# Target attention on eight cores: an extra pair of banks for layer 1 at the start, fewer and longer softmax groups, a ring of keys

## The edit

The softmax groups become 16, 12, 12, 8, 8, 4 and 4 pairs (seven, before nine), with 20 buffers for layer 2's output (before 12). The keys live in a ring of 40 pairs, and a load waits until the pair whose place it takes has been pooled. Eight named steps pool two pairs. Layer 1 of pair 2 goes into two banks of the second tensor, so that pairs 3 and up use the two buffers shifted by one. ScalarE casts layer 2's weights, VectorE writes the weights of pair 3 ahead of the bias half, and the matmuls of L907 are seven, before nine.

```diff
--- before.py
+++ after.py
@@ -31,7 +31,7 @@
 LEAST_DENOMINATOR = 1e-12
 
 
-GROUPS = (8, 8, 8, 8, 8, 8, 8, 4, 4)
+GROUPS = (16, 12, 12, 8, 8, 4, 4)
 
 SPREAD_BY_PE = 2
 
@@ -51,6 +51,7 @@
 LAG_MASKED = 5
 LAG_SOFTMAX = 7
 LAG_POOL = 12
+TWO_POOLED = (29, 32, 35, 38, 51, 53, 55, 57)
 
 
 POOLED_BY_ACT = 6
@@ -62,14 +63,15 @@
 
 WARM_HEAD = 8
 WARM_GAP = 2
-WARM_SPREAD = 9
+WARM_SPREAD = 7
 
 WEIGHT_BUFS = 3
 LAYER1_BUFS = 2
 LAYER2_BUFS = 3
 HIDDEN1_BUFS = 3
 SPLIT1_BUFS = 4
-HIDDEN2_BUFS = 12
+HIDDEN2_BUFS = 20
+KEY_BUFS = 40
 SPREAD_BUFS = 2
 
 SPREAD_PARTS = 4
@@ -78,7 +80,7 @@
 FIRST_CHUNKS = 5
 
 
-CHUNKS_BEFORE_SPREADS = 11
+CHUNKS_BEFORE_SPREADS = 13
 CHUNKS_PER_SPREAD = 2
 
 
@@ -112,7 +114,7 @@
         g = GROUP_OF[p]
         if g < FIRST_BY_PE - 1:
             soonest = max([GROUP_LAST[g] + LAG_POOL, *POOL_STEP.values()])
-            at_once = 1 if soonest < N_PAIRS else 2
+            at_once = 2 if soonest in TWO_POOLED or soonest >= N_PAIRS else 1
             full = sum(step == soonest for step in POOL_STEP.values()) >= at_once
             POOL_STEP[p] = soonest + full
     LAST_SPREAD = [p for p in POOLED_BY_DVE if GROUP_OF[p] == FIRST_BY_PE - 1]
@@ -121,6 +123,7 @@
     LATE_SOFTMAX_STEP = N_PAIRS + 1
 
     HIGH_STEP = {p: p + LAG_SPLIT1 for p in (0,)}
+    SPARE_PAIR = LAYER1_BUFS
 
     SPLIT_AT_ONCE = N_PAIRS - 4
 
@@ -132,6 +135,7 @@
     STEPS = N_PAIRS + LAG_LAYER2
     DVE_STEPS = WHOLE[0] + LAG_SPLIT1
     assert max(POOL_STEP.values()) < DVE_STEPS
+    assert KEY_BUFS in CHUNK_START and N_PAIRS - KEY_BUFS < FIRST_PAIR_BY_PE - POOLED_BY_ACT
 
     EARLY_PAIRS = GROUP_START[FIRST_BY_PE - 1]
     PRODUCT_PAIR = GROUP_START[-1]
@@ -170,7 +174,7 @@
         biases = sb("biases", [P, HALVES, n_users])
 
 
-        keys = sb("keys", [P, N_PAIRS, W])
+        keys = sb("keys", [P, KEY_BUFS, W])
         key_weights = sb("key_weights", [P, H1])
         user_weights = sb("user_weights", [P, WEIGHT_BUFS, 2, H1])
         hidden1 = sb("hidden1", [P, HIDDEN1_BUFS, HALVES, W])
@@ -276,6 +280,18 @@
 
             return [g for g in range(FIRST_BY_PE) if GROUP_LAST[g] + lag == t]
 
+        def layer1_bank(pair, h):
+
+            if pair == SPARE_PAIR:
+                return second_ps[:, LAYER2_BUFS - 1 + h]
+            return layer1_ps[:, (pair - (pair > SPARE_PAIR)) % LAYER1_BUFS, h]
+
+        def last_in_bank(pair):
+
+            if pair <= SPARE_PAIR:
+                return -1
+            return pair - LAYER1_BUFS - (pair - LAYER1_BUFS <= SPARE_PAIR)
+
         def wait_high1(eng, pair):
 
             of_dve = sum(p <= pair for p in HIGH_STEP)
@@ -350,7 +366,9 @@
         def _(sp):
             def load_keys(c):
                 a, b = CHUNK_START[c], CHUNK_START[c] + CHUNKS[c]
-                sp.dma_start(keys[:, a:b].rearrange("p a b -> p (a b)"), keys_t[:, a * W:b * W]
+                slot = a % KEY_BUFS
+                wait(sp, pooled_done, b - KEY_BUFS)
+                sp.dma_start(keys[:, slot:slot + CHUNKS[c]].rearrange("p a b -> p (a b)"), keys_t[:, a * W:b * W]
                              ).then_inc(keys_loaded[c], 16)
 
             mask_of = mask.rearrange("a (s n) -> (a s) n", s=2)
@@ -437,7 +455,7 @@
 
                 wait_spread(pool, pair)
                 nc.gpsimd.tensor_tensor(spread_of(pair), spread_of(pair),
-                                        keys[:, pair].rearrange("p (s n) -> p s n", s=2), ALU.mult
+                                        keys[:, pair % KEY_BUFS].rearrange("p (s n) -> p s n", s=2), ALU.mult
                                         ).then_inc(products_done, 1)
 
             pool.wait_ge(selectors_ready, QUADRANTS * LATE_ROWS)
@@ -463,8 +481,12 @@
                                  ACT.Identity, bias=b1_sb[:, 0:1]).then_inc(bias_by_act, 1)
             act.wait_ge(bias_by_act, 1)
 
+            def split_high_w2():
+                act.wait_ge(second_loaded, 16)
+                nc.scalar.copy(w2_high[:], w2_sb).then_inc(w2_high_ready, 1)
+
             def hidden_layer1(pair):
-                b, ps = pair % HIDDEN1_BUFS, pair % LAYER1_BUFS
+                b = pair % HIDDEN1_BUFS
 
                 act.wait_ge(layer1_done, pair + 1)
                 if pair == 1:
@@ -475,7 +497,7 @@
                 for h in range(HALVES if pair > 0 else 1):
                     for s in range(2):
                         user = 2 * pair + s
-                        last = nc.scalar.activation(hidden1[:, b, h, users(s)], layer1_ps[:, ps, h, users(s)],
+                        last = nc.scalar.activation(hidden1[:, b, h, users(s)], layer1_bank(pair, h)[:, users(s)],
                                                     ACT.Relu, bias=biases[:, h, user:user + 1])
                 last.then_inc(hidden1_done, 1)
 
@@ -488,7 +510,8 @@
 
             def hidden_layer2(pair):
 
-                act.wait_ge(scores_done, GROUP_OF[pair - HIDDEN2_BUFS] + 1)
+                if pair >= HIDDEN2_BUFS:
+                    act.wait_ge(scores_done, GROUP_OF[pair - HIDDEN2_BUFS] + 1)
                 if pair in WHOLE:
                     for s in range(2):
                         act.wait_ge(last_layer2_done, s + 1)
@@ -532,6 +555,8 @@
                         high1(pair)
                 for g in groups_at(t, LAG_SOFTMAX):
                     exponentials(g)
+                if t == LAG_SPLIT1:
+                    split_high_w2()
                 for pair in pairs_at(t, LAG_HIDDEN1):
                     hidden_layer1(pair)
                 for pair in pairs_at(t, LAG_HIDDEN1):
@@ -578,10 +603,8 @@
                                                    biases[:, 1, s:s + 1], 0.0, ALU.add, ALU.max)
                 last.then_inc(first_hidden1_by_dve, 1)
 
-            def split_w2():
+            def split_low_w2():
                 dve.wait_ge(second_loaded, 16)
-                nc.vector.tensor_copy(w2_high[:], w2_sb).then_inc(w2_high_ready, 1)
-
                 dve.wait_ge(w2_high_ready, 1)
                 nc.vector.tensor_tensor(w2_low[:], w2_sb, w2_high[:].bitcast(F32), ALU.subtract
                                         ).then_inc(w2_low_ready, 1)
@@ -681,7 +704,7 @@
                     weights_of_keys = [late_row(2 * pair + s, N_KEYS) for s in range(2)]
                 for s in range(2):
                     last = nc.vector.scalar_tensor_tensor(
-                        out=weights_of_keys[s], in0=keys[:, pair, users(s)], scalar=1.0,
+                        out=weights_of_keys[s], in0=keys[:, pair % KEY_BUFS, users(s)], scalar=1.0,
                         in1=weights_of_keys[s], op0=ALU.mult, op1=ALU.mult,
                         accum_out=pooled[:, 2 * pair + s:2 * pair + s + 1])
                 last.then_inc(pooled_done, 1)
@@ -690,7 +713,7 @@
 
                 dve.wait_ge(spread_done, 2 * (PRODUCT_PAIR + 2 - FIRST_PAIR_BY_PE))
                 of_users = second_ps[:, 0:2, 0:N_KEYS]
-                nc.vector.tensor_tensor(of_users, keys[:, PRODUCT_PAIR].rearrange("p (s n) -> p s n", s=2), of_users,
+                nc.vector.tensor_tensor(of_users, keys[:, PRODUCT_PAIR % KEY_BUFS].rearrange("p (s n) -> p s n", s=2), of_users,
                                         ALU.mult).then_inc(late_product_done, 1)
 
             def normalise(g):
@@ -706,12 +729,12 @@
 
             for t in range(DVE_STEPS):
                 for pair in pairs_at(t, 0):
-                    weights(pair)
+                    if pair != LAG_SPLIT1:
+                        weights(pair)
                 if t == 2:
+                    weights(LAG_SPLIT1)
                     last_bias_half()
                     last_half_of_first_pair()
-                if t == LAG_SPLIT1:
-                    split_w2()
                 if t == GROUPS[0]:
                     find_masked_score()
                 for g in groups_at(t, LAG_SOFTMAX):
@@ -719,6 +742,8 @@
                     find_top(g)
                 for pair in due(HIGH_STEP, t):
                     high1(pair)
+                if t == LAG_SPLIT1:
+                    split_low_w2()
                 for pair in pairs_at(t, LAG_HIDDEN2):
                     if pair not in HIDDEN2_BY_ACT:
                         hidden_layer2(pair)
@@ -782,19 +807,19 @@
                                      start=False, stop=True).then_inc(bias_product_done, 1)
 
             def layer1(pair):
-                b, ps = pair % WEIGHT_BUFS, pair % LAYER1_BUFS
+                b = pair % WEIGHT_BUFS
                 if pair in CHUNK_START:
 
                     pe.wait_ge(keys_loaded[CHUNK_START.index(pair)], 16)
 
                 pe.wait_ge(weights_ready, pair + 1)
-                wait(pe, hidden1_done, pair - LAYER1_BUFS + 1)
-                if pair == LAYER1_BUFS:
+                wait(pe, hidden1_done, last_in_bank(pair) + 1)
+                if last_in_bank(pair) == 0:
                     pe.wait_ge(first_hidden1_by_dve, 1)
                 for h in range(HALVES):
                     for s in range(2):
```

(4 more changed lines are left out.)

## The program it belongs to

```python
q = query[:, None, :]                               # 1024 users, 200 keys each, D = 128
qe = broadcast_to(q, keys.shape)
att_in = concatenate([qe, keys, qe - keys, qe * keys], axis=-1)
h = relu(att_in @ W1 + b1)                          # 512 -> 256, float32
h = relu(h @ W2 + b2)                               # 256 -> 128
scores = (h @ W3 + b3)[..., 0]                      # 200 scores of each user
scores = where(mask > 0, scores, -10000.0)
probs = softmax(scores, axis=-1) * (mask > 0)
denom = probs.sum(axis=-1, keepdims=True)
probs = where(denom > 0, probs / maximum(denom, 1e-12), 0)
user_interest = einsum('bn,bnd->bd', probs, keys)   # 1024 x 128
```

## Where the time went without the edit

| | before |
|---|---|
| time, median of 3 runs | 189.79 us (189.71 to 189.99) |
| time of the profiled execution, and its span | 189.77 us, 187.9 us |
| busy: TensorE, VectorE, ScalarE | 182.5, 169.7, 166.8 us |
| chain that ended last: TensorE, DMA, VectorE | 94%, 3%, 1% |
| in it: layer 1 (L796), layer 2 (L815), scores (L842), L907 | 47%, 37%, 7%, 1% |
| windows of 20 us, TensorE / ScalarE / VectorE busy: 50 to 70 | 20.00 / 17.24 / 19.67 us |
| 70 to 90 | 19.89 / 19.92 / 19.37 us |
| 110 to 130 | 20.00 / 19.48 / 19.05 us |
| L907, nine matmuls | 2.36 us from 180.23 us |
| L869 of the last group | from 182.52 us, its weight load behind DVE kept L657 |
| granted clock, all cores | 0.995 to 1.0 |

### One profiled run, no edit

One profiled execution on the slowest core, in us unless ns is written; L12 is line 12 of the kernel. 1 busy time (PEld: TensorE's weight loads), 2 busy tenths in 40 slices (PEclk: granted clock), 3 DMA queues, 4 the chain that ended last, 5 costly groups with the idle time before them and its releaser, 6 DMA issues.

```text
span 187.9 us, 3965 instructions; the slowest of 8 cores (186.8 to 187.9 us)
## 1 busy us (share of the span) xinstructions
PE 182.5 (97%) x1239; PEld 172.9 (92%) x1239; DVE 169.7 (90%) x509; ACT 166.8 (89%) x414; POOL 11.5 (6%) x44
## 2 busy tenths in 40 slices
PE   7999999999999999999999999999999999999991
PEld 7889999899999999899998999899998999899861
DVE  2499999979999999999999999999999999997775
ACT  3099999599995999999999999999998999999594
POOL 8300000000000000000000000000000000000290
PEclk9999999999999999999999999999999999999999
DMA  5899970003891199707890397408700173007600
GB/s 141 218 294 332 321 266 6 3 3 81 254 326 42 31 220 189 270 3 88 258 333 24 42 216 280 170 3 101 252 1 6 28 188 140 3 3 112 249 7 4
DMA packets 8501, 25.87 MB, mean 138 GB/s; under 512 B 1712, under 2 KB 2848, under 8 KB 8480
## 3 DMA queue, kind: packets, MB, share of 16 engines
q1 hardware_dynamic: 8480, 25.62, 48.4%
HBM read 25.46 MB, written 0.16 MB: 136 GB/s over the span
## 4 chain that ended last, share of the span: by engine, by line
PE 94%; DMA 3%; DVE 1%; SPq 0%; issue 0%
PE layer_ps L796 47%; PE second_ps L815 37%; PE second_ps L842 7%; DMA keys<-keys_t 3%; PE second_ps L907 1%; PE second_ps L826 1%; DVE layer_ps L683 1%; PE layer_ps L869 1%; PE second_ps L869 0%; DVE second_ps L683 0%; DVE second_ps L693 0%; PE second_ps L781 0%; SPq L384 0%; SPq L383 0%; DVE pooled L705 0%
## 5 line engine op out<-in xcount | busy, mean ns | idle before, releaser
L796 PE MATMUL layer_ps<-keys,user_weights 128*128 128x200 f32 x512 | 98.0, 335 | 0.3 <-DMA keys<-keys_t 0.2
L478 ACT ACTIVATE hidden<-layer_ps,biases 128x200 f32<-128x200 f32 x254 | 93.2, 517 | 2.4 <-PE layer_ps L796 1.9
L796 PEld LDWEIGHTS layer_ps<-keys,user_weights 128*128 128x128 f32 x512 | 88.1, 190 | 3.2 <-issue 2.6
L620 DVE TENSOR_TENSOR hidden_low<-hidden,hidden_high 128x800 fp32r<-128x800 f32 x63 | 62.2, 988 | 4.0 <-ACT hidden_high L487 3.1
L487 ACT CAST hidden_high<-hidden 128x800 fp32r<-128x800 f32 x62 | 60.0, 968 | 0.7
L601 DVE SCALAR_TENSOR_TENSOR user_weights<-first_sb,key_weights 128x256 f32<-128x256 f32 x128 | 55.7, 477 | 0.3 <-DMA first_sb<-first 0.3
L815 PE MATMUL second_ps<-hidden_high,w_high 128*128 128x400 f32 x126 | 52.1, 414 | 0.0
L815 PE MATMUL second_ps<-hidden_high,w_low 128*128 128x400 f32 x126 | 43.4, 344 | 0.0
L815 PE MATMUL second_ps<-hidden_low,w_high 128*128 128x400 f32 x126 | 43.2, 343 | 0.0
L501 ACT ACTIVATE hidden<-second_ps,second_sb 128x400 f32<-128x400 f32 x47 | 34.2, 731 | 0.1
L683 DVE SCALAR_TENSOR_TENSOR spread<-keys,spread 128x200 f32<-128x200 f32 x100 | 32.3, 361 | 0.0
(11 more groups left out here) (56 smaller groups left out, 63.2 us busy)
## 6 DMA issues: line engine op xcount, KB each, us to landing
keys<-keys_t SPq DMA_DIRECT2D x15, 800.0 KB, 12.6
spread<-kept_dram SPq DMA_DIRECT2D x28, 402.0 KB, 7.9
keys<-keys_t SPq DMA_DIRECT2D x4, 200.0 KB, 5.4
kept_dram<-kept SPq DMA_DIRECT2D x28, 3.1 KB
first_sb<-first SPq DMA_DIRECT2D x1, 256.0 KB, 2.8
first_sb<-first SPq DMA_DIRECT2D x1, 192.0 KB, 3.1
second_sb<-second SPq DMA_DIRECT2D x1, 129.5 KB, 5.6
first_sb<-first SPq DMA_DIRECT2D x1, 128.0 KB, 5.0
```

Of the source, the lines that this page charges most:

```text
L478: last = nc.scalar.activation(hidden1[:, b, h, users(s)], layer1_ps[:, ps, h, users(s)], ACT.Relu, bias=biases[:, h, user:user + 1])
L620: nc.vector.tensor_tensor(hidden1_low[:, b], hidden1[:, pair % HIDDEN1_BUFS], hidden1_high[:, b].bitcast(F32), ALU.subtract).then_inc(low1 ...
L796: last = nc.tensor.matmul(layer1_ps[:, ps, h, users(s)], user_weights[:, b, s, h * P:(h + 1) * P], keys[:, pair, users(s)], start=True, st ...
```

## A guess before measuring

The prediction took TensorE to bound the kernel, so only its own work and its waits at the ends could give time. 0.8 (head) + 0.6 (middle) + 0.1 (end) = 1.5 us off 189.79 gave 188.3, range 187.6 to 189.5.

## Timing with the edit

Faster: a run takes 0.54% less time than it did.

The changed kernel takes 188.88 us (median of 5 runs, 188.53 to 188.96), the kernel before in the same series 189.76 us. The ratio is 0.9946, 95% interval 0.9923 to 0.9969: 0.9 us faster (0.6 to 1.5 by the interval). In some runs further down, one each of the kernel before, the start alone, the cut bursts, the nine warm-ups and the ring, some cores ran at a lower granted clock (212.67 to 223.54 us), and medians leave these out. The profiled execution took 188.53 us, with a longest span of 186.3 us where it was 187.9 us.

The account below looks back on a forecast made before the run.

Parts of the forecast that it names:

- TensorE sets the pace: Middle: TensorE has no idle time in most 20 us windows; only its own work and waits at both ends give time.
- The way to the other side that was named: Three long groups: double pooling or ScalarE without catch-up holds TensorE back some 0.5 us each, 190.6 us; slower 0.08.
- two bursts fewer give 0.6 us: Middle: some 0.15 us of a score burst is fixed, as much or more at its edges; 0.3 to 0.7 off.
- 0.8 us at the start: Head: layer 2 of pair 0 waits for low(0) on VectorE; moving work ahead of it takes 0.8 us off.
- two warm-ups fewer: End: last spread waits for kept scores, which end about when nine warm-up matmuls do; 0.1 us off at most.
- no new wait from late pooling and reloaded keys: Pooling starts 8 steps later, eight double steps fit VectorE's slack, keys reload many steps ahead; no new wait expected.
- the sum, 1.5 us: Whole kernel: head 0.8, middle 0.6 and end 0.1 us, together 1.5 us off 189.79, giving 188.3.

## Review

### Why the prediction came near: the sizes were off in every term

The 0.9 us have two causes of about the same weight in the time. The first: the scores of a softmax group are taken in one burst of small matmuls on TensorE, which bounds the kernel, and there are two bursts fewer. A burst costs TensorE 0.36 us beside 0.168 us for each pair in it. With the new groups alone (and the buffers, the ring of keys and the double pooling that go with them) the middle of the run, from the second layer 2 to the first spread by TensorE, shrank from 160.86 to 159.97 us and the kernel took 189.07 us where the one before took 189.55: 0.9 us in the stretch, 0.5 in the time. It is the bursts and not the softmaxes: with the seven groups kept and their scores cut into three bursts more, the middle grew by 1.06 us and the kernel took 189.42 on the chip where, with whole bursts and an end 0.2 us longer, it took 188.59.

The second is the start, from the first layer 1 to the second layer 2: with the edits of the start alone it got up to 0.5 us shorter (8.84 to 8.30) and the kernel took 189.00 us, 0.5 us less. With groups and start together, and nine matmuls without use at the end as before, it took 188.59, 0.96 less: the two add up.

- **Forecast: TensorE sets the pace, so only its own work and its waits at the ends count.** Right. Steps without a burst last 2.44 to 2.45 us before and after, and two softmaxes fewer on ScalarE and VectorE, and pooling two pairs in eight steps, change nothing in them. The way to the other side that was named, double pooling that holds TensorE back, did not come about. Its price, 190.6 us, is also not worked out: 0.5 us in each of three groups on 188.3 make 189.8, and the steps behind them, which it counts in, have no number.
- **Forecast: two bursts fewer give 0.6 us, each with 0.15 fixed and as much again or a little more at its edges.** Right in kind, too small: 0.89 us. The part inside the burst was right (0.17 us measured), and the two edges hold 0.1 us each, so a burst costs 0.36 and two cost 0.72. The other 0.17 or so is a wait that the forecast did not see: the step with the third burst took 4.32 us before instead of 4.14, as the burst started only once ScalarE's ReLU was done. The Trainium skill, TensorEngine Tiling (Array Packing), Key Properties, says that changing the tiling mode drains TensorE. The score matmuls use 32 columns and the others 128, so a burst changes it twice; the fixed 0.36 us agrees with that rule, but no run here separates the drain from the rest of it.
- **Forecast: 0.8 us at the start.** This is the step that failed. It took VectorE's chain to the low part of pair 0 (what the first layer 2 waits for) as what ends last, and asked only how much shorter that gets. The chain did get 0.8 us shorter: from the start of pair 1's layer 1 to the end of the low part it was 4.46 us and is 3.67. But with that, TensorE's own three layer 1s end last, 3.92 us from pair 1 to the first layer 2 where it was 4.52, so 0.6 was to be had. The start got 0.57 us shorter by the median of the cores. On cores 1 and 0 of the profiled run even less of it was kept (8.94 and 8.48 us instead of 8.27), as TensorE now asks for the keys of pair 4 before they are there. With a transfer of their own for these keys no core waited for them and the kernel took 188.33 us, but that this is the transfer's doing isn't shown: other runs with the old transfer had no such wait either.
- **Forecast: two warm-ups fewer (matmuls without use ahead of the last spread) give at most 0.1 us.** 0.2 on every core: from the first spread by TensorE to the last one it took 5.85 us, now 5.65. The spread waited for the warm-ups before, and waits for the kept scores now. With nine put back it was 5.85 again.
- **Forecast: no new wait from late pooling and reloaded keys.** Right for this combination: TensorE has none there. (A new wait came from elsewhere, the shifted banks of layer 1: one core of eight lost 0.3 us in the middle, waiting for ScalarE.) It depends on the order of the transfers. With the ring but groups of 8 pairs, a load that waited for pooling held back the spread that pooling needed, and the kernel took 213.69 us.
- **Forecast: the sum, 1.5 us, comes off the time.** The terms add up to 0.57 + 0.89 + 0.20 = 1.66 us and the time fell by 0.9. Two things lie between. The metric takes the slowest core, and how soon the keys come varies from core to core: the longest span was 187.5 to 188.2 us in 19 runs of the kernel before, by the median 187.8, and 186.3 to 186.8 in 5 of the changed one, 186.7 by the median: 1.1 us less, in different series. (The series of the changed kernel ran some 0.2 us slower for the kernel before, 189.76 against 189.55.) And with the long groups the time exceeds the longest span by 2.1 to 2.3 us, where it is 1.7 to 1.9 in the kernel before, with the new start alone and with the ring alone: 0.4 us that no span shows. It goes with the long groups. It is neither the ring (1.8 to 1.9 us with it alone) nor the size of the spread transfers (1.8 us with these doubled in the kernel before, one run), nor the length of the bursts (2.1 to 2.3 us with them cut to eight pairs and fewer). Its cause stays open. What remains of the long groups, the 20 buffers of layer 2's output, the double pooling steps and the shorter programs, was not tried by itself.

So 188.3 us was forecast and 188.88 measured, inside the range. The mechanisms were mostly right, but that the sum of the stretches (1.5 forecast, 1.66 measured) came so near is luck: the start was taken 0.2 us too large, the middle 0.3 and the end 0.1 too small.

### What to carry to other kernels

When an engine is saturated, count how often its stream switches between kinds of work: fit the step time against the size of a batch, and the intercept (0.36 us here) times the batches is what fewer and longer ones can give. Then test it in the time as well: here 0.9 us in the stretch left 0.5. When a chain before a wait is shortened, work out what ends second to last, here the waiting engine's own work and then, on some cores, a transfer; the gain stops there. A ring whose loads wait for consumers must not stand, in one queue, ahead of what those consumers need.

### What the runs showed of the hardware that was not expected

- Work of 12 or 16 pairs in one burst of 32-column matmuls costs 0.36 us and beyond that exactly in proportion: 1.02, 1.70, 2.37 and 3.04 us for 4, 8, 12 and 16 pairs.
- The time less the longest span is nearly a constant of a program, and not the same for all: 1.74 to 1.92 us in 19 runs of the kernel before, 2.09 to 2.28 in seven with the longer groups. The one with the larger difference has fewer instructions (3915 against 3965).
- A stall of TensorE is paid twice. With the ring of keys put into the kernel before, it was idle for 7.7 us up to 82.76 us, in which the granted clock fell from 1.00 to 0.50 (2.4 to 1.2 GHz). It then took 0.54 us for a matmul of 400 columns that had taken 0.34, and the granted clock was back at 1.00 only from the window of 88 to 90 us.
